# A recommendation tower on Trainium2: the sixth group of fields is picked instead of gathered in the first chunk, and the late loads are held

### What is the reference?

```python
e = jnp.stack([tbl_f[ids[:, f]] for f in range(40)], axis=1)      # 2048 x 40 x 32; tables of 1000 to 125000 rows
xi, xj = e[:, idx_i, :], e[:, idx_j, :]                           # all 780 pairs i < j
t = jnp.einsum('bpe,pef->bpf', xi, W)
p = jnp.einsum('bpf,bpf->bp', t, xj)
h = p @ dense_w + dense_b                                         # 16 numbers
z = (h - mean(h)) * rsqrt(var(h) + 1e-3) * gamma + beta
h = concatenate([z, dense_ctx], axis=1)
h = maximum(h @ W_top1 + b_top1, 0); h = maximum(h @ W_top2 + b_top2, 0)
y = h @ W_top3
```

### Which lines change?

Group 5 is now of a kind that depends on the chunk: picked in chunk 0 (10 blocks, its tables have 1250 rows), gathered in chunks 1 to 3. The fields are reordered so that group 5 holds small tables. One table more (640 KB) is loaded and split, by both engines at pairs 3 and 5 of chunk 0. Queued loads from that table on wait until the first gathered group has landed. The picks of chunk 0's group 3 run at pairs 1 to 3 instead of 0 to 3, those of group 5 at pairs 6 to 11, and a part of their comparisons goes to ScalarE. The picks for chunk 1 sit at pairs 13 to 38 of chunk 0 (before: 6 to 14, 30 to 38, 40 to 48). The first gathered group is transposed after pair 0's multiplications, not before them, and the splits of group 3's table follow the comparisons of group 1 instead of lying between them.

```diff
-KINDS = "PPGPGGGGGG"
+KINDS = ["PPGPGPGGGG"] + ["PPGPGGGGGG"] * (CHUNKS - 1)
-PICK_V = [8, 8, 8]
+PICK_V = [8, 8, 8, 10]
-COLS_AT = {FIRST[s] - 3 if FIRST[s] >= 3 else NP - 3: s for s in GATHER_S}
+for _c, _s in GATHERS:
+    if FIRST[_s] >= 3:
+        COLS_AT[_c][FIRST[_s] - 3] = (_c, _s)
+    elif _c > 0:
+        COLS_AT[_c - 1][NP - 3] = (_c, _s)
+    else:
+        COLS_AT[_c][0] = (_c, _s)
-PICK_AT = {p: [(g, v)] for g, at in enumerate((6, 30, 40)) for v, p in enumerate([*range(at, at + 4), *range(at + 5, at + 9)])}
-OWN_PICKS = {p: [(2, 2 * p), (2, 2 * p + 1)] for p in range(4)}
+PICK_AT = [{13 + n + n // 12: [(n // 8, n % 8)] for n in range(24)},
+           {p: [(g, v)] for g, at in enumerate((6, 30, 40)) for v, p in enumerate([*range(at, at + 4), *range(at + 5, at + 9)])}]
+OWN_PICKS = {1: [(2, 0), (2, 1), (2, 2)], 2: [(2, 3), (2, 4), (2, 5)], 3: [(2, 6), (2, 7)],
+             6: [(3, 0), (3, 1)], 7: [(3, 2), (3, 3)], 8: [(3, 4), (3, 5)], 9: [(3, 6)], 10: [(3, 7), (3, 8)], 11: [(3, 9)]}
+SPLIT_AT = (3, 5)
-def by_vector(c, v):
-    return c == 0 or v % 2 == 0
+def by_vector(c, g, v):
+    if c == 0:
+        return g < 2 or v % 4 != 1
+    return v % 2 == 0
...
             load_w(1)
+            sp.wait_ge(gathered[0][0], 16 * TURNS)
+            load_table(3)
+            load_wide(0, 3)
             load_w(2)
             load_dw(slice(DW_EARLY, None), dw_late_in)
...
-                    if v in (2, 3, 4, 5):
-                        (split_rest if v < 4 else split_low)(g + 1, v % 2)
+                    if g == 0 and v in (2, 3, 4, 5):
+                        (split_rest if v < 4 else split_low)(1, v % 2)
+            for half in (0, 1):
+                split_rest(2, half)
+            for half in (0, 1):
+                split_low(2, half)
...
-            for s in GATHER_S:
-                if FIRST[s] < 3:
-                    cols(0, s)
...
+                        if p in SPLIT_AT:
+                            for half in (0, 1):
+                                (split_rest if p == SPLIT_AT[0] else split_low)(3, half)
+                    if p in COLS_AT[c]:
+                        cols(*COLS_AT[c][p])
```

More of the change, by code:

```diff
@@ L22 @@
 ROW = SLOTS * EMB
-KINDS = "PPGPGGGGGG"
-PICK_S = [s for s in range(GROUPS) if KINDS[s] == "P"]
-GATHER_S = [s for s in range(GROUPS) if KINDS[s] == "G"]
+KINDS = ["PPGPGPGGGG"] + ["PPGPGGGGGG"] * (CHUNKS - 1)
+PICK_S = [s for s in range(GROUPS) if KINDS[0][s] == "P"]
+GATHER_S = [s for s in range(GROUPS) if KINDS[1][s] == "G"]
 PICK_P = 128
-PICKED = ((2, 3, 12, 17), (19, 24, 32, 33), (34, 35, 36, 37))
-PG, GG = len(PICK_S), len(GATHER_S)
-GATHERED = (38, 39, 4, 5, 7, 8, 9, 10, 13, 15, 16, 18, 25, 26, 31, 0, 11, 20, 21, 23, 29, 1, 6, 14, 22, 27, 28, 30)
+GG = len(GATHER_S)
+GATHERED = (38, 39, 9, 10, 13, 15, 16, 18, 4, 5, 7, 8, 25, 26, 31, 0, 11, 20, 21, 23, 29, 1, 6, 14, 22, 27, 28, 30)
+PICKED = ((2, 3, 12, 17), (19, 24, 32, 33), (34, 35, 36, 37), GATHERED[8:12])
 FIELD_AT = [f for s in range(GROUPS) for f in
             (PICKED[PICK_S.index(s)] if s in PICK_S else GATHERED[SLOTS * GATHER_S.index(s):SLOTS * GATHER_S.index(s) + SLOTS])]
-PICK_V = [8, 8, 8]
+PICKS = [(c, PICK_S.index(s)) for c in range(CHUNKS) for s in range(GROUPS) if KINDS[c][s] == "P"]
+GATHERS = [(c, s) for c in range(CHUNKS) for s in range(GROUPS) if KINDS[c][s] == "G"]
+PG = len(PICK_S)
+PICK_V = [8, 8, 8, 10]
 STAGE_AT = [sum(PICK_V[:g]) * SLOTS * EMB for g in range(PG + 1)]
@@ L70 @@
 TURNS = CB // 32
-COLS_AT = {FIRST[s] - 3 if FIRST[s] >= 3 else NP - 3: s for s in GATHER_S}
-PIECES = [(g, v) for g in range(PG) for v in range(PICK_V[g])]
-PICK_AT = {p: [(g, v)] for g, at in enumerate((6, 30, 40)) for v, p in enumerate([*range(at, at + 4), *range(at + 5, at + 9)])}
-OWN_PICKS = {p: [(2, 2 * p), (2, 2 * p + 1)] for p in range(4)}
+COLS_AT = [{} for c in range(CHUNKS)]
+for _c, _s in GATHERS:
[10 more added lines that the diff above has]
+SPLIT_AT = (3, 5)
 DW_EARLY = 4 * 8
 def picks_at(c, p):
-    return PICK_AT.get(p, []) if c + 1 < CHUNKS else []
+    return PICK_AT[min(c, 1)].get(p, []) if c + 1 < CHUNKS else []
 MLP_KINDS = [("cent", 0), ("var", 0)] + [("layer1", m) for m in range(M1)] + [("layer2", m) for m in range(M2)] \
@@ L97, in block_no @@
 def block_no(c, g, v):
-    return c * BLOCKS + PIECES.index((g, v))
-BLOCKS = len(PIECES)
-def by_vector(c, v):
-    return c == 0 or v % 2 == 0
-def hots_made(c, g, v, vector):
[L112 to L116, removed]
+    return BLOCKS.index((c, g, v))
+BLOCKS = [(c, g, v) for c, g in PICKS for v in range(PICK_V[g])]
+def by_vector(c, g, v):
+    if c == 0:
+        return g < 2 or v % 4 != 1
+    return v % 2 == 0
+def hots_made(c, g, v, vector):
+    return sum(by_vector(*block) == vector for block in BLOCKS[:block_no(c, g, v) + 1])
 def side_uses():
@@ L152, in tower @@
         hot = sb("hot", [PICK_P, HOT_RING, SLOTS, CB], BF16)
-        iota_sb = sb("iota_sb", [PICK_P, 2, PICK_V[0]])
+        iota_sb = sb("iota_sb", [PICK_P, 2, 18])
         dw = sb("dw", [128, NH * 2, DENSE])
@@ L226, in group_no, with group_ok, iota_of @@
         def group_no(c, s):
-            return c * PG + PICK_S.index(s) + 1 if s in PICK_S else c * GG + GATHER_S.index(s) + 1
-        def group_ok(s):
-            return pick_ok if s in PICK_S else cols_ok
+            return PICKS.index((c, PICK_S.index(s))) + 1 if KINDS[c][s] == "P" else GATHERS.index((c, s)) + 1
+        def group_ok(c, s):
+            return pick_ok if KINDS[c][s] == "P" else cols_ok
+        def iota_of(g, v):
+            return slice(v + (8 if PICK_V[g] == 10 else 0), v + (8 if PICK_V[g] == 10 else 0) + 1)
         def mlp_no(c, n):
@@ L248, in _ @@
             pool.dma_start(wide_scratch, pick_ids).then_inc(ids_cast, 16)
[L249 to L265, removed]
+            for c, s in GATHERS:
+                j = GATHER_S.index(s)
+                if group_no(c, s) == 1:
+                    pool.wait_ge(index_ok, 1)
+                if group_no(c, s) == 2:
+                    pool.wait_ge(index_ok, GG)
+                if group_no(c, s) == STAGE_SLOT + 1:
+                    pool.wait_ge(part_low, 2 * PG)
+                if group_no(c, s) > X_RING:
+                    pool.wait_ge(cols_ok, group_no(c, s) - X_RING)
+                for n in range(TURNS):
+                    pool.indirect_dma_start(
+                        x_rows[:, ring_of(c, s), n, :], None, table,
+                        bass.IndirectOffsetOnAxis(ap=index[:, j, c, n:n + 1], axis=0),
+                    ).then_inc(gathered[c % 2][j], 16)
         @block.sync
@@ L269, in load_wide @@
             def load_wide(c, g):
-                n = c * PG + g
+                n = PICKS.index((c, g))
                 if n >= 2:
-                    cc, gg = divmod(n - 2, PG)
+                    cc, gg = PICKS[n - 2]
                     sp.wait_ge(hot_dve, hots_made(cc, gg, PICK_V[gg] - 1, True))
-                    if cc > 0:
+                    if (cc, gg) >= (0, 2):
                         sp.wait_ge(hot_act, hots_made(cc, gg, PICK_V[gg] - 1, False))
@@ L314, in _ @@
                              dense_ctx[CHUNKS - 1, :, j * 128:(j + 1) * 128]).then_inc(last_in, 16)
-            for c in range(1, CHUNKS):
-                for g in range(PG):
-                    load_wide(c, g)
+            for c, g in PICKS[PG:]:
+                load_wide(c, g)
         @block.scalar
@@ L341, in hots @@
                 n = block_no(c, g, v)
+                pick_n = PICKS.index((c, g))
                 if v <= 1:
-                    act.wait_ge(wide_in[(c * PG + g) % 2], 16 * ((c * PG + g) // 2 + 1))
+                    act.wait_ge(wide_in[pick_n % 2], 16 * (pick_n // 2 + 1))
                 if n >= HOT_RING:
                     act.wait_ge(hot_used, n - HOT_RING + 1)
-                nc.scalar.activation(hot[:, n % HOT_RING, :, :], wide[:, (c * PG + g) % 2, :, :], ACT.Square,
-                                     bias=iota_sb[:, 1, v:v + 1]).then_inc(hot_square, 1)
+                nc.scalar.activation(hot[:, n % HOT_RING, :, :], wide[:, pick_n % 2, :, :], ACT.Square,
+                                     bias=iota_sb[:, 1, iota_of(g, v)]).then_inc(hot_square, 1)
                 act.wait_ge(hot_square, hots_made(c, g, v, False))
@@ L404, in _ @@
             act.wait_ge(iota_in, 16)
-            for g in range(PG):
+            for g in range(3):
                 for half in (0, 1):
@@ L409, in _ @@
                     split_mid(g, half)
-                if g == 1:
-                    cols_out(0, 0)
-            cols_out(0, 1)
+                if g >= 1:
+                    cols_out(0, g - 1)
+            for p in range(OWN_LEAD):
+                for g, v in OWN_PICKS.get(p, []):
+                    if not by_vector(0, g, v):
+                        hots(0, g, v)
             for c in range(CHUNKS):
                 for p in range(NP):
-                    if c == 0 and p in OWN_PICKS:
-                        for g, v in OWN_PICKS[p]:
```

(55 more changed lines are left out.)

### What did one profiled run look like?

One profiled execution on the slowest core, in us unless ns is written; L12 is line 12 of the kernel. 1 busy time (PEld: TensorE's weight loads), 2 busy tenths in 40 slices (PEclk: granted clock), 3 DMA queues, 4 the chain that ended last, 5 costly groups with the idle time before them and its releaser, 6 DMA issues.

```text
span 625.4 us, 10944 instructions
## 1 busy us (share of the span) xinstructions
PE 587.6 (94%) x4600; PEld 169.8 (27%) x4600; DVE 535.3 (86%) x524; ACT 184.2 (29%) x155; POOL 433.0 (69%) x453
## 2 busy tenths in 40 slices
PE   2779887999999989999999999999999999999977
PEld 1222222223222222222322232222222222223223
DVE  5879777899999975799999997799999997789971
ACT  3207250033706601055721731054720101000011
POOL 6777777777777777777777777777777777774000
PEclk9989889899999996999999999999999999999997
DMA  7790100001020110001010110000000001010000
GB/s 224 198 298 15 47 14 15 13 14 48 15 49 14 44 19 13 15 14 48 15 47 16 14 49 14 15 14 14 15 15 15 15 14 15 14 15 9 1 1 0
DMA packets 20337, 22.51 MB, mean 36 GB/s; under 512 B 9264, under 2 KB 17408, under 8 KB 20032
## 3 DMA queue, kind: packets, MB, share of 16 engines
q0 software_dynamic: 14368, 7.42, 8.1%
q1 hardware_dynamic: 5792, 14.29, 7.4%
q10 hardware_dynamic: 128, 0.11, 0.1%
HBM read 21.82 MB, written 0.06 MB: 35 GB/s over the span
## 4 chain that ended last, share of the span: by engine, by line
POOL 62%; issue 20%; PE 16%; DVE 1%; DMA 1%; ACT 0%; SPq 0%; DVEq 0%
POOL x_rows L262 62%; PE t_ps L604 6%; PE h_ps L619 6%; PE t_ps L718 1%; PE side_ps L653 1%; PE t_ps L609 1%; PE side_ps L650 0%; DVE u L465 0%; DMA x_rows<-in_table,index 0%; PE t_ps L709 0%; DMA base<-in_base_rows 0%; ACT z_last L376 0%; DVE ln_rstd L476 0%; DVE hid L564 0%; ACT h_sums L358 0%
## 5 line engine op out<-in xcount | busy, mean ns | idle before, releaser
L262 POOL DMA_INDIRECT x_rows<-in_table,index x448 | 432.0, 964 | 137.8 <-issue 136.3
L465 DVE TENSOR_TENSOR u<-t_ps,x_cols 128x1024 f32<-128x1024 f32 x400 | 464.1, 1213 | 46.5 <-PE t_ps L604 44.7
L604 PE MATMUL t_ps<-x_cols,w_sb 32*128 32x512 f32 x1440 | 237.4, 652 | 7.5 <-DVE u L465 6.6
L619 PE MATMUL h_ps<-u,dw 128*16 128x512 f32 x1600 | 216.7, 606 | 0.0
L604 PEld LDWEIGHTS t_ps<-x_cols,w_sb 32*128 32x128 f32 x1440 | 76.2, 186 | 173.2 <-issue 100.8
L589 PE MATMUL side_ps<-hot,parts 128*32 128x512 bf16 x1152 | 81.0, 397 | 14.4 <-DVE hot L502 13.6
L346 ACT ACTIVATE hot<-wide,iota_sb 128x2048 bf16<-128x2048 f16 x36 | 71.8, 1995 | 59.8 <-PE side_ps L589 57.8
L349 ACT ACTIVATE hot<-hot 128x2048 bf16<-128x2048 bf16 x36 | 68.8, 1910 | 1.1
L619 PEld LDWEIGHTS h_ps<-u,dw 128*16 128x16 f32 x1600 | 36.9, 96 | 108.4 <-issue 72.7
L589 PEld LDWEIGHTS side_ps<-hot,parts 128*32 128x32 bf16 x1152 | 24.0, 98 | 90.8 <-issue 54.8
L609 PE MATMUL t_ps<-x_cols,w_sb 64*128 64x512 f32 x160 | 41.5, 629 | 7.6 <-DVE u L465 7.5
(11 more groups left out here) (47 smaller groups left out, 67.1 us busy)
## 6 DMA issues: line engine op xcount, KB each, us to landing
x_rows<-in_table,index POOLq DMA_INDIRECT x448, 2.4
wide<-wide_scratch SPq DMA_DIRECT2D x12, 512.0 KB
x_rows<-in_pick_tables SPq DMA_DIRECT2D x3, 512.0 KB, 6.3
dw<-in_dense_w SPq DMA_DIRECT2D x4, 336.0 KB
w_sb<-in_w_pairs SPq DMA_DIRECT2D x1, 1216.0 KB
w_sb<-in_w_pairs SPq DMA_DIRECT2D x1, 960.0 KB, 15.3
w_sb<-in_w_pairs SPq DMA_DIRECT2D x1, 704.0 KB, 8.9
w_sb<-in_w SPq DMA_DIRECT2D x1, 512.0 KB
```

The source lines that it names most:

```text
L262: pool.indirect_dma_start(x_rows[:, ring_of(c, s), n, :], None, table, bass.IndirectOffsetOnAxis(ap=index[:, j, c, n:n + 1], axis=0),).the ...
L465: nc.vector.tensor_tensor(u[:, n % U_RING], t_ps[:, n % T_RING], x_cols[:, g:g + 1, :].to_broadcast([128, 2, CB]), ALU.mult).then_inc(u_ok, 1)
L604: last = nc.tensor.matmul(t_ps[:, n % T_RING, i, :], w_sb[rows, at:at + ROW], x_cols[rows, x_of(c, a), :], start=True, stop=True)
L619: last = nc.tensor.matmul(h_ps[32 * r:32 * r + DENSE, :], dw[:, 4 * p + r, :], u[:, n % U_RING, i, :], start=p == 0, stop=p == NP - 1)
```

### How long did it take before?

| | before |
|---|---|
| time, median of 3 (us) | 625.92 (625.84 to 626.43) |
| profiled execution: its time / its span (us) | 627.2 / 625.4 |
| mean granted clock of TensorE | 0.973 |
| busy: PE / DVE / ACT / POOL | 94% / 86% / 29% / 69% |
| GpSimd's indirect DMA issues | 448 |
| HBM read | 21.82 MB |

### What was predicted before the run?

Gathers were taken to set the pace in chunk 0, TensorE later. Gain 20 us (12 in chunk 0, 6.4 later waits, 1.5 start), cost 6.5: 625.9 - 20 + 6.5 = 612.4, said as 612 us, range 604 to 620.

### What happened to the run time?

New time over old: 0.9766, so faster.

| | before | after |
|---|---|---|
| time, median of 4 (us) | 625.88 (625.52 to 626.43) | 612.14 (609.30 to 613.86) |
| ratio to before, 95% interval | | 0.9766 (0.9744 to 0.9788) |
| span of the profiled execution (us) | 625.4 | 610.4 |
| mean granted clock of TensorE | 0.973 | 0.986 |
| GpSimd's indirect DMA issues | 448 | 432 |

What follows compares the result with a forecast made beforehand.

Steps and rivals of the forecast that it cites:

- Nearly all 19.5 us of waits for gathered rows go: VectorE's waits before transposes whose rows had not landed, 13.1 us in chunk 0 and 6.4 us later, nearly all vanish.
- 20.3 us earlier: GpSimd's queue: with a group of 16 gathers taken out, every later group lands 20.3 us earlier.
- Of 17 us lost in chunk 0, 12 come back: Chunk 0's last transpose came at 151.4 us where work counts gave 134 us; 12 of 17 us expected back.
- 1.5 us at the start: Start of chunk 0: moving the splits out of group 1's comparisons gains 1.5 us.
- 6.5 us are added: Chunk 0: net cost of ten pick blocks, seven comparisons and four split passes, with no overlap, 6.5 us.
- the net of 7 us for chunk 0: Chunk 0: 12 us back and 1.5 us at the start, less the added 6.5 us.
- The 24 blocks in that count: Chunk 0's pick blocks, put at 18 us of TensorE beside 38 pairs at 87 us, all done at 134 us.
- The held loads let the first group land sooner: Start of chunk 0: first gathered group lands sooner, as late loads no longer share the DMA engines; no separate size.
- the strongest way to a miss: ScalarE's comparisons and handoffs in pairs 1 to 11 stall TensorE, using up the 20 us; near 628 us; slower 0.04.
- 6.4 predicted: Chunks after chunk 0: VectorE's 6.4 us of later waits for gathered rows counted as gain.

### Why was the prediction right in its time, and where its steps were off?

**The cause.** The kernel is faster because 16 indirect DMAs were taken out of GpSimd's serial queue. With the change in full but those 16 DMAs issued again, into a tile that no one reads, it took 629.77 us (ratio to before 1.0054, 1.0033 to 1.0076), against 612.14 us (0.9766) with them out. With the hold and the new order at the start taken out, and the rest of the change kept, it took 610.96 us (0.9759, 0.9717 to 0.9800). With all the rest of the change but group 5 gathered, it took 628.12 us (1.003). GpSimd issues the indirect DMAs back to back, 0.30 us apart, for the whole program, and behind the crowded start a group's rows are there about 1.4 us after the last of its 16: before the change, the last issue for group 6 of the last chunk ended at 511.74 us, and VectorE, which had been waiting, transposed the group at 513.19 us. So every item taken out of the queue moves all later landings. The prediction named this cause and gave 612 us; 612.14 us was measured.

**"Nearly all 19.5 us of waits for gathered rows go": this step failed.** The prediction held that the gathers set the pace in chunk 0 and TensorE later, moved every later landing 20.3 us earlier, and took it that the queue then had slack. Two things were left out. The queue was not a matter of chunk 0: in the kernel before, the chain that ended last ran through GpSimd for 62% of the span plus 20% of issue, to the landing for group 6 of the last chunk. And TensorE and VectorE, once freed, run up to 19.0 us earlier as well, so they meet the queue again. Of 19.5 us, 14.1 went: 12.5 of the 13.1 us in chunk 0, but only 1.6 of the 6.4 us later. Leaving 15 more indirect DMAs out in chunk 1 took off about 5 us more (606.93 us, ratio 0.9686 against 0.9766), and then TensorE made up 93% of the chain.

**The landings moved 16.4 us, not 20.3 us.** The last DMA for group 6 of the last chunk is issued as the 400th before and the 384th after; its group was transposed at 513.19 and 496.80 us, both right behind a wait. The indirect DMAs ahead of that landing got slower, 977 ns in the mean against 967: 10 ns x 384 = 3.8 us, which is the missing 3.9 us. The slowest of them ran beside the added comparisons and splits of VectorE (below). With the 16 DMAs put back beside the pick, that transpose came at 515.58 us, 2.4 us later than before with the same number of DMAs.

**"Of 17 us lost in chunk 0, 12 come back; 1.5 us at the start; 6.5 us are added": the net of 7 us for chunk 0 was too small.** At pair 47 of chunk 0 the kernel was 11.1 us ahead. With the 5.8 us that the picked group costs net (below), about 17 us must have come back, an estimate from these two figures: the term mis-sized is the 12 us, as all that was counted as lost returned. (The 24 blocks in that count come to 20 us at 81.0 us for 96, not to 18, which makes the loss 15 us by the same rows.) A part of it was clock: over 50 to 75, 75 to 100 and 100 to 125 us the granted clock was 0.93, 0.93 and 0.86 before the change and 0.93, 1.00 and 1.00 after; how many of the 17 us that was isn't told apart. The pairs did start 1.8 us earlier (26.89 us against 28.72), but with the old order at the start, where they began at 28.61 us, the time was no worse, 610.96 us: that term lies off the path that sets the end.

**"The held loads let the first group land sooner": the hold is not what does it.** The wait of 4.14 us at 34 us is gone, but it is also gone without the hold. The load of group 5's ids must wait for a buffer that the comparisons of group 1 use, and all later loads stand behind it in SyncE's queue: it was issued at 26.85 us with the old order at the start, and the first group was transposed at 28.07 us with no wait; with the new order it was issued at 24.30 us, and the transpose at 32.05 us had no wait either.

**"A net cost of 6.5 us for the ten blocks and the splits": the size was near.** With GpSimd's queue out of the way in both, leaving the pick out brought 5.8 us (606.93 to 601.14 us), net of a new wait of 4.02 us. Stalls of over 1 us at each of 18 blocks, the strongest way to a miss, did not come: TensorE stood 15.1 us in all ahead of its pick matmuls, 14.4 us before the change. (By the prediction's own sum they would have led to 630 us, not 628.)

**So the sum.** In the two profiles: 11.1 us from chunk 0 (7 predicted), 7.9 us more by the end of chunk 1 (2.7 us for the wait at group 6 of chunk 1, which is gone, and about 4 us for the half clock behind it), and 4.0 us given back in chunks 2 and 3, where the queue sets the pace again (net 3.9 us for the later chunks, 6.4 predicted). Of these 4.0 us, 1.4 us are half clock: from group 6 to group 9 of the last chunk it took 62.2 us before and 63.6 us after, but 62.1 us in the kernel without the hold, whose clock did not fall there. That makes 15.0 us in the two profiles, 13.7 us by the medians, and 13.5 us were predicted. The two parts were off by 4.1 and by 2.5 us in opposite directions, so that the total came this near is in part luck.

### What carries over to other kernels?

Where one engine's serial queue feeds another, read the chain of waits to its end: if it runs through that queue for four fifths of the span, as here, what leaves the queue anywhere ahead of the last landing counts, and it counts only until the freed consumer meets the queue again. Put the item back alone, with its result unused, to tell its place in the queue from the work that replaced it. An explicit hold in front of late loads may add nothing, as the hold may be there already, as a buffer's wait in the same in-order queue.

### What did the runs show of the hardware?

**An indirect DMA's issue gets longer beside some VectorE work.** In the kernel after, GpSimd and VectorE between 41 and 57 us:

```profile
41.45 0.94 POOL L278 DMA_INDIRECT x_rows<-in_table,index  x1 [0.30 <-issue]
41.72 1.56 DVE L518 TENSOR_TENSOR x_rows<-x_rows,parts 128x640 f32<-128x640 f32 x2 [0.33 <-ACT parts L351]
...
48.39 1.41 DVE L533 TENSOR_SCALAR hot<-wide,iota_sb 128x2048 bf16<-128x2048 f16 x2
48.59 1.36 POOL L278 DMA_INDIRECT x_rows<-in_table,index  x1 [0.30 <-issue]
49.71 1.55 DVE L523 TENSOR_TENSOR parts<-x_rows,parts 128x640 bf16<-128x640 f32 x2
50.26 1.83 POOL L278 DMA_INDIRECT x_rows<-in_table,index  x1 [0.30 <-issue]
...
52.51 2.32 DVE L494 TENSOR_TENSOR u<-t_ps,x_cols 128x1024 f32<-128x1024 f32 x2
53.63 0.94 POOL L278 DMA_INDIRECT x_rows<-in_table,index  x1 [0.30 <-issue]
```

Beside the multiplications, which read PSUM and SBUF, one takes 0.94 us. The one at 48.59 us, beside a comparison and the start of a split pass, took 1.36 us, and the one at 50.26 us, beside split passes, which read two SBUF tensors, 1.83 us. But the one at 41.45 us also ran beside a split pass and took 0.94 us, and with the 16 DMAs put back, the one beside the same split passes, at 50.27 us, took 1.09 us: such work can lengthen an issue, and doesn't each time. The Trainium skill, GPSIMD Engine Reference, section Specifications, says that GpSimd's SBUF interfaces are shared with VectorE, with contention for VectorE instructions with two SBUF inputs or in a 2-port mode. The trace agrees for the split pass at 50.26 us, with 1.83 us against 0.94, and not for the one at 41.45 us, with 0.94 us; no run here varied the inputs of a VectorE instruction alone.

**A wait of 2.7 us can cost 6 or 7 us.** The granted clock (third from the end, behind the five engines' busy times) behind three waits of VectorE, in order: before, behind 2.71 us at 230 us; after, behind 2.75 us at 497 us; before, behind 2.62 us at 533 us.

```profile
230.00:240.00 10.00, 7.96 (x26) 1.92 (x24) 6.52 (x7) 0.69 (x1) 7.56 (x9) 0.70 0.08 13
240.00:250.00 10.00, 10.00 (x53) 2.51 (x52) 5.76 (x5) 1.38 (x2) 7.56 (x9) 0.79 0.08 13
```

```profile
500.00:505.00 5.00, 5.00 (x16) 1.16 (x18) 2.02 (x2) 0.69 (x1) 3.78 (x5) 0.50 0.10 13
```

```profile
525.00:535.00 10.00, 9.40 (x54) 2.21 (x50) 6.51 (x7) 0.00 (x0) 7.56 (x9) 1.00 0.10 15
535.00:545.00 10.00, 9.92 (x58) 2.52 (x58) 8.13 (x8) 0.69 (x1) 7.56 (x9) 1.00 0.10 15
```

And the kernel without the hold, behind a wait of 2.88 us at 497 us, the counterpart of the second:

```profile
500.00:505.00 5.00, 5.00 (x32) 1.26 (x35) 4.07 (x4) 1.38 (x2) 3.78 (x5) 1.00 0.11 13
```

TensorE's timeline behind the four waits, with its stop in brackets:

```profile
232.30 1.13 PE L609 MATMUL t_ps<-x_cols,w_sb 64*128 64x512 f32 x4 [2.04 <-DVE u L465]
498.68 1.97 PE L642 MATMUL t_ps<-x_cols,w_sb 64*128 64x512 f32 x4 [1.85 <-DVE u L494]
535.08 1.13 PE L604 MATMUL t_ps<-x_cols,w_sb 32*128 32x512 f32 x4 [0.68 <-DVE u L465]
498.65 1.13 PE L641 MATMUL t_ps<-x_cols,w_sb 64*128 64x512 f32 x4 [1.98 <-DVE u L493]
```

TensorE had stood still for about 2 us in the first two (2.04 and 1.85 us), and then ran for some microseconds at the lower level, 1.2 GHz: 0.50 of full speed. From group 6's to group 7's transpose of chunk 1 it took 22.2 us before, with the fall, and 18.3 us after, without it: 3.9 us on top of the wait. At the third wait, as long, TensorE still had other matmuls to do and stood for 0.68 us only; full clock followed. In the kernel without the hold it stood for 1.98 us and full clock followed all the same. The Trainium skill, TensorE: Matmul & The Clock Gate, section "What's actually happening", says that the clock is at half unless recent activity releases it; the first two cases agree, with 0.70 and 0.50 behind TensorE's stops of 2.04 and 1.85 us, and the last shows that a stop of that length does not always lose it.
